# Sums of squares of the incoming x from block Gram matrices on TensorE, with FFN input and sum in one PSUM bank

## What was changed

The four squares of a tile of incoming x (rows of 1024 values with an accumulated sum) leave ScalarE. In their place each of the projection's 32 matmuls is followed by one with the same stationary block of xT_s that also takes this block as its moving operand. Eight of these, over the channels, accumulate a 128x128 Gram matrix in pb[7]; its diagonal holds the sums of squares of 128 tokens. VectorE multiplies each of the four matrices by the identity and adds up along the row (accum_out). In the input phase the FFN sum moves from pb[7] to the second half of pb[6], whose first half holds the FFN input, so ffn_in also waits until the sum before has been read. The output phase keeps its banks. The variance now waits for the new semaphore v_gr, and the wait of the x1 adds for the squares goes.

```diff
--- before.py
+++ after.py
@@ -127,6 +127,8 @@
     r1_s = r12_s[:, 0:NCH * ME // 2].bitcast(BF16).rearrange("p (c n) -> p c n", n=ME)
     r2_s = r12_s[:, NCH * ME // 2:].bitcast(BF16).rearrange("p (c n) -> p c n", n=D)
     ob_s = r12_s[:, NCH * ME // 2:].rearrange("p (s n) -> p s n", n=D)
+    gj_s = x2w_s[:].rearrange("p b n -> p (b n)").bitcast(BF16)[:, 0:512].rearrange(
+        "p (b n) -> p b n", n=128)
     wqf_s = r12_s[:, 0:NCH * D].rearrange("p (c n) -> p c n", n=D)
     h_s = hbuf_s[:].bitcast(BF16).rearrange("p (h n) -> p h n", n=256)
     px_s = hbuf_s[:, 0:D]
@@ -144,7 +146,7 @@
              "p_xt", "s_xt", "v_xt", "ld_wq", "ld_wk", "ld_wkT", "ld_wt", "ld_wqc", "d_wqc",
              "v_ones", "v_const", "v_wqab", "v_wmz", "p_mean", "v_win", "s_wm", "v_wm", "v_wqc",
              "p_weff", "v_weffx", "p_wefft", "v_weff", "p_wg", "v_wg", "p_y0", "v_y0",
-             "p_pj", "v_pj", "v_t0", "v_var0", "s_ln0", "s_r0", "s_sq", "v_st", "p_tr", "s_sT",
+             "p_pj", "v_pj", "v_gr", "v_t0", "v_var0", "s_ln0", "s_r0", "s_sq", "v_st", "p_tr", "s_sT",
              "v_h", "p_dg", "s_g", "p_wg1", "v_xw", "p_x1", "v_x1", "v_t1", "v_var1",
              "s_ln1", "s_r1", "s_ri", "v_sc", "p_rr", "s_rr",
              "v_pm", "p_tp", "v_mx", "v_mc", "v_nb", "v_nd", "p_bc", "v_sub", "s_exp", "v_dn",
@@ -189,9 +191,6 @@
     sq_end, n_sq = {}, 0
     for si in range(nseq):
         for k in range(-1, NT + 3):
-            if k + 1 < NT:
-                n_sq += 4
-                sq_end["a", si, k + 1] = n_sq
             if 0 <= k - 2 < NT:
                 n_sq += 4
                 sq_end["b", si, k - 2] = n_sq
@@ -320,19 +319,22 @@
         e.wait_ge(S["v_wg"], 2)
         e.wait_ge(S["ld_row64"], 16)
 
-        def ffn_in(f):
+        def ffn_in(f, apart):
             e.wait_ge(S["v_st"], f + 1)
             e.wait_ge(S["s_sT"], f)
+            if not apart:
+                e.wait_ge(S["s_g"], 2 * f)
             for b in range(2):
                 mm = e.matmul(pb[6][:, blk(b)], st_s[:, f % 2, b].rearrange("p h n -> p (h n)"),
                               eyeb_s[:], start=True, stop=True)
             mm.then_inc(S["p_tr"], 1)
 
-        def ffn_sum(f):
+        def ffn_sum(f, apart):
             e.wait_ge(S["s_g"], 2 * f)
+            sums = pb[7][:, 0:256] if apart else pb[6][:, 256:512]
             for h in range(FI):
                 e.wait_ge(S["v_h"], FI * f + h + 1)
-                e.matmul(pb[7][:, 0:256], w2d_s[:, h, :], h_s[:, (FI * f + h) % NHS, :],
+                e.matmul(sums, w2d_s[:, h, :], h_s[:, (FI * f + h) % NHS, :],
                          start=(h == 0), stop=(h == FI - 1)).then_inc(S["p_dg"], 1)
 
         def turn(t):
@@ -374,13 +376,17 @@
                     e.wait_ge(S["v_pj"], 2 * q)
                     if k > 0:
                         e.wait_ge(S["v_st"], fidx(si, 0, k))
+                    e.wait_ge(S["v_gr"], 4 * q)
                     for b in range(4):
                         for c in range(NCH):
-                            mm = e.matmul(pb[4][:, b * NA:(b + 1) * NA], xT_s[:, k, c, blk(b)],
+                            e.matmul(pb[4][:, b * NA:(b + 1) * NA], xT_s[:, k, c, blk(b)],
                                           wa_s[:, c, :], start=(c == 0), stop=(c == NCH - 1))
+                            mm = e.matmul(pb[7][:, blk(b)], xT_s[:, k, c, blk(b)],
+                                          xT_s[:, k, c, blk(b)], start=(c == 0),
+                                          stop=(c == NCH - 1))
                     mm.then_inc(S["p_pj"], 1)
                 if 0 <= k - 1 < NT:
-                    ffn_in(fidx(si, 0, k - 1))
+                    ffn_in(fidx(si, 0, k - 1), False)
                 if si == 0 and k + 1 < NT:
                     turn(k + 1)
                 if 0 <= k - 2 < NT:
@@ -393,7 +399,7 @@
                                       wx_s[0:65, D:D + NA], start=True, stop=True)
                     mm.then_inc(S["p_wg1"], 1)
                 if 0 <= k - 1 < NT:
-                    ffn_sum(fidx(si, 0, k - 1))
+                    ffn_sum(fidx(si, 0, k - 1), False)
                 if 0 <= k - 2 < NT:
                     t = k - 2
                     for u in range(8):
@@ -571,7 +577,7 @@
                 if 0 <= k - 2:
                     outputs(si, k - 2, 1)
                 if 0 <= k - 1 < NT:
-                    ffn_in(fidx(si, 1, k - 1))
+                    ffn_in(fidx(si, 1, k - 1), True)
                 if k < NT:
                     products(si, k, 1)
                 if 0 <= k - 2:
@@ -581,7 +587,7 @@
                 if 0 <= k - 2:
                     outputs(si, k - 2, 3)
                 if 0 <= k - 1 < NT:
-                    ffn_sum(fidx(si, 1, k - 1))
+                    ffn_sum(fidx(si, 1, k - 1), True)
                 if k < NT:
                     products(si, k, 3)
                 if 0 <= k - 1 < NT:
@@ -737,8 +743,15 @@
                     e.tensor_tensor(out=stats["t0"][:, blocks(t)], in0=xs_s[:, blocks(t), 0],
                                     in1=xs_s[:, blocks(t), 0], op=ALU.mult).then_inc(
                         S["v_t0"], 1)
+                    e.wait_ge(S["v_gr"], 4 * q)
+                    for b in range(4):
+                        nb = 4 * t + b
+                        e.scalar_tensor_tensor(out=gj_s[:, b, :], in0=pb[7][:, blk(b)], scalar=1.0,
+                                               in1=eyef_s[:], op0=ALU.mult, op1=ALU.mult,
+                                               accum_out=stats["ss0"][:, nb:nb + 1]).then_inc(
+                            S["v_gr"], 1)
                     e.wait_ge(S["v_t0"], q + 1)
-                    e.wait_ge(S["s_sq"], sq_end["a", si, t])
+                    e.wait_ge(S["v_gr"], 4 * q + 4)
                     e.scalar_tensor_tensor(out=stats["t0"][:, blocks(t)],
                                            in0=stats["t0"][:, blocks(t)], scalar=-1.0 / D,
                                            in1=stats["ss0"][:, blocks(t)], op0=ALU.mult,
@@ -1055,11 +1067,12 @@
             e.activation(out=sT_s[:, f % 2, :], in_=pb[6][:, 0:256], func=AF.Identity,
                          bias=chan_s[:, 0:1], scale=1.0).then_inc(S["s_sT"], 1)
 
-        def ffn_out(f, dst):
+        def ffn_out(f, dst, apart):
             e.wait_ge(S["p_dg"], FI * (f + 1))
-            e.activation(out=dst[:, 0:256], in_=pb[7][0:64, 0:256], func=AF.Identity,
+            sums = pb[7][:, 0:256] if apart else pb[6][:, 256:512]
+            e.activation(out=dst[:, 0:256], in_=sums[0:64, :], func=AF.Identity,
                          bias=kap_s[0:64, 0:1], scale=1.0).then_inc(S["s_g"], 1)
-            e.activation(out=dst[:, 256:512], in_=pb[7][64:128, 0:256], func=AF.Identity,
+            e.activation(out=dst[:, 256:512], in_=sums[64:128, :], func=AF.Identity,
                          bias=kap_s[64:128, 0:1], scale=1.0).then_inc(S["s_g"], 1)
 
         def turned_out(t):
@@ -1090,13 +1103,9 @@
                     turned_out(k + 1)
                 if 0 <= k < NT:
                     ln_exp("t0", "r0", k, "v_var0", "s_ln0", "s_r0", si * NT + k)
-                if k + 1 < NT:
-                    e.wait_ge(S["ld_xN%d" % (k + 1)], 16 * (si + 1))
-                    for b in range(4):
-                        square(sq_end["a", si, k + 1] - 4 + b, 4 * (k + 1) + b, "ss0")
                 if 0 <= k - 1 < NT:
                     t = k - 1
-                    ffn_out(fidx(si, 0, t), gte_s[0:64, t * TT:(t + 1) * TT])
+                    ffn_out(fidx(si, 0, t), gte_s[0:64, t * TT:(t + 1) * TT], False)
                 if 0 <= k - 2 < NT:
                     t = k - 2
                     for b in range(4):
@@ -1140,7 +1149,7 @@
                 if k > 0:
                     if k > 1:
                         e.wait_ge(S["p_o"], 8 * (si * NT + k - 1))
-                    ffn_out(fidx(si, 1, k - 1), go_s)
+                    ffn_out(fidx(si, 1, k - 1), go_s, True)
                 if k < NT:
                     sq(k, 3)
 
```

## What the kernel has to compute

```python
def _layernorm(x, axis=-1, eps=1e-5):
    m = jnp.mean(x, axis=axis, keepdims=True)
    v = jnp.var(x, axis=axis, keepdims=True)
    return (x - m) / jnp.sqrt(v + eps)

def _L0_ffn_ref(x, Win, bin_, W1, b1, W2, b2, Wout, bout):   # 64 channels, 16 inner units each
    s = jnp.einsum('btd,dm->btm', x, Win) + bin_
    h = jax.nn.relu(s[..., None] * W1 + b1)
    g = jnp.einsum('btmh,mh->btm', h, W2) + b2
    return jnp.einsum('btm,md->btd', g, Wout) + bout

x = L0_attn_hidden_states                       # 16 x 4096 x 1024, float32
x = x + 0.5 * _L0_ffn_ref(_layernorm(x), ...)   # the input phase
x = x + _L0_attn_ref(_layernorm(x), ...)        # additive attention, pooled queries and keys
x = x + 0.5 * _L0_ffn_ref(_layernorm(x), ...)   # the output phase
```

## Baseline

| | before |
|---|---|
| time, median of 3 runs | 1010.5 us (1009.74 to 1011.83) |
| the profiled execution | 1008.25 us, span of its slowest core 1006.7 us |
| spans of the eight cores | 1002.8 to 1006.7 us |
| mean granted TensorE clock, by core | 0.799 to 0.805 |
| busy share: TensorE, VectorE, ScalarE | 73%, 55%, 34% |
| squares on ScalarE (192 of 1024 columns) | 202.9 us busy, 1057 ns each |
| core 7, 560 to 600 us (input phase of sequence 1): TensorE, VectorE, ScalarE busy | 31.32, 31.04, 32.60 us of 40, clock 0.59 |
| core 7, 760 to 1000 us (output phase): the same | 218.62, 138.62, 59.15 us of 240, clock 0.97 |

### Its profile

How to read it: one execution, slowest core, us unless ns; L and a number is a source line. 1 busy time by engine, 2 the same in 40 slices (tenths; PEclk the granted TensorE clock), 3 DMA queues, 4 the chain that set the end, 5 groups by cost and what they waited for, 6 DMA issues and landing times.

```text
span 1006.7 us, 16412 instructions; the slowest of 8 cores (1002.8 to 1006.7 us)
## 1 busy us (share of the span) xinstructions
PE 735.5 (73%) x5198; PEld 361.9 (36%) x5198; DVE 558.6 (55%) x1531; ACT 340.0 (34%) x675; POOL 29.3 (3%) x41
## 2 busy tenths in 40 slices
PE   0367777645459999999985778655449999999995
PEld 0154534213324444444432333213324444444441
DVE  3527577742242256666665687763242246666666
ACT  0458687430001122222223788550001123222221
POOL 1000000000000000000000100000000000000000
PEclk9977776655569999999995555556568999999996
DMA  5999780004300414888899990000700001222224
GB/s 166 173 181 169 124 141 1 1 1 79 90 1 1 64 22 106 172 172 167 173 181 213 160 165 2 1 0 15 154 1 1 1 2 63 98 91 85 85 84 167
DMA packets 37447, 89.88 MB, mean 89 GB/s; under 512 B 3506, under 2 KB 11954, under 8 KB 36724
## 3 DMA queue, kind: packets, MB, share of 16 engines
q0 software_dynamic: 25632, 44.34, 30.8%
q1 hardware_dynamic: 11732, 44.50, 11.9%
HBM read 97.51 MB, written 35.65 MB: 132 GB/s over the span
## 4 chain that ended last, share of the span: by engine, by line
PE 59%; DVE 17%; issue 10%; ACT 8%; DMA 3%; DVEq 1%; POOLq 1%; ACTq 0%; POOL 0%; SPq 0%
PE pb L548 22%; PE pb L335 8%; PE pb L513 6%; DVE xN_s L782 6%; ACT junk_s L1040 5%; PE pb L564 3%; PE pb L555 3%; PE pb L403 3%; DVE hbuf_s L691 2%; PE pb L433 2%; DMA wxt_s<-woutT_l 2%; PE pb L551 2%; PE pb L491 1%; PE pb L458 1%; DVE r_s L989 1%
## 5 line engine op out<-in xcount | busy, mean ns | idle before, releaser
L1040 ACT ACTIVATE junk_s<-xN_s 128x1024 bf16<-128x1024 bf16 x192 | 202.9, 1057 | 256.0 <-DVE xN_s L935 218.9
L548 PE MATMUL pb<-m_s,xT_s 128*128 128x512 bf16 x1024 | 257.7, 380 | 1.2 <-DVE mg_s L925 1.2
L935 DVE SCALAR_TENSOR_TENSOR xN_s<-pb,stat_r,xN_s 128x512 bf16<-128x512 f32 x128 | 96.0, 750 | 134.8 <-PE pb L555 134.8
L335 PE MATMUL pb<-hbuf_s,w2d_s 128*128 128x256 bf16 x512 | 118.0, 315 | 34.8 <-DVE hbuf_s L691 34.7
L691 DVE TENSOR_SCALAR hbuf_s<-sT_s,inner_s,nb_s 128x256 bf16<-128x256 bf16 x512 | 136.5, 346 | 8.4 <-ACT sT_s L1055 8.4
L548 PEld LDWEIGHTS pb<-m_s,xT_s 128*128 128x128 bf16 x1024 | 95.8, 97 | 121.0 <-issue 13.3
L551 PE MATMUL pb<-m_s,xT_s 128*128 128x66 bf16 x512 | 99.0, 193 | 0.0
L782 DVE TENSOR_TENSOR xN_s<-pb,xN_s 128x512 bf16<-128x512 f32 x128 | 83.4, 687 | 13.8 <-PE pb L403 10.5
L335 PEld LDWEIGHTS pb<-hbuf_s,w2d_s 128*128 128x128 bf16 x512 | 50.0, 100 | 104.8 <-issue 93.6
L403 PE MATMUL pb<-wx_s,gte_s 65*128 65x512 bf16 x128 | 66.5, 543 | 25.8 <-DVE xN_s L782 24.8
L989 DVE TENSOR_TENSOR r_s<-pb,xN_s 128x512 f32<-128x512 f32 x128 | 81.5, 680 | 6.6 <-PE pb L564 5.1
(11 more groups left out here) (179 smaller groups left out, 667.2 us busy)
## 6 DMA issues: line engine op xcount, KB each, us to landing
out<-r_s SPq DMA_DIRECT2D x64, 512.0 KB, 3.3
xN_s<-xN POOLq DMA_DIRECT2D x16, 1024.0 KB, 23.6
xT_s<-xT POOLq DMA_DIRECT2D x8, 1024.0 KB, 16.6
r_s<-wqT_l SPq DMA_DIRECT2D x1, 4096.0 KB, 16.6
r_s<-wkT_l POOLq DMA_DIRECT2D x2, 2048.0 KB, 29.4
r_s<-wq_l POOLq DMA_DIRECT2D x2, 2048.0 KB, 16.6
m_s<-wk_l POOLq DMA_DIRECT2D x2, 2048.0 KB, 15.9
r_s<-wt_l POOLq DMA_DIRECT2D x2, 2048.0 KB, 24.3
```

The costliest lines, as they stand in the source:

```text
L335: e.matmul(pb[7][:, 0:256], w2d_s[:, h, :], h_s[:, (FI * f + h) % NHS, :], start=(h == 0), stop=(h == FI - 1)).then_inc(S["p_dg"], 1)
L548: e.matmul(out[:], xT_s[:, k, c, blk(b)], m_s[:, c, half(v)], start=(c == 0), stop=False)
L935: e.scalar_tensor_tensor(out=xN_s[:, nb, half(v)], in0=pb[pair + v][:], scalar=stats["r1"][:, nb:nb + 1], in1=xN_s[:, nb, half(v)], op0=AL ...
L1040: e.activation(out=junk_s[:], in_=xN_s[:, nb, :], func=AF.Square, bias=0.0, scale=1.0, accum_out=stats[key][:, nb:nb + 1]).then_inc(S["s_s ...
```

## Forecast, written ahead of the run

The prediction took the input phase's tile-to-tile loop of waits as the bound: 21 us in sequence 0 plus 27 us in sequence 1, less 4 to 5 us from filling, sum 43 us, giving 1052 us, range 1034 to 1067.

## Timing with the edit

New time over old: 1.0384, so slower.

| | before | changed |
|---|---|---|
| time, median | 1011.2 us | 1050.8 us |
| ratio, 95% interval | | 1.0384 (1.0362 to 1.0406) |
| the profiled execution | 1008.25 us | 1050.7 us |
| spans of the eight cores | 1002.8 to 1006.7 us | 1041.4 to 1049.2 us |
| mean granted TensorE clock, by core | 0.799 to 0.805 | 0.807 to 0.816 |

What follows compares the result with a forecast made beforehand.

Steps and rivals of the forecast that it cites:

- The squares taken away: ScalarE's four squares of x a tile fill idle time in steady tiles; only pipeline filling gives back 4 to 5 us.
- The Gram matmuls, 2.5 to 3 us a tile: 32 added 128-column matmuls in the projection block lie on the input-phase loop: 2.5 to 3 us, 2.7 in the sum.
- The diagonal sums, 1.2 us less 0.5 us of slack: Four VectorE sums before variance and inner products: some 1.2 us a tile, 0.5 us of slack subtracted in sequence 1.
- The sum by sequences: Input phases: sequence 0 adds 2.6 us a tile, 21 us; sequence 1 3.4 us, 27 us; filling returns 4 to 5.
- The shared bank: FFN sum sharing the FFN input's bank in the input phase adds no wait, as the sum is read long before.
- The strongest case for the other side: Denser block keeps TensorE's fast clock all phase, VectorE's share hides: 1009 us; chances 0.03 faster, 0.03 within 0.2%.

## Afterwards

### Why the prediction was right, and which of its terms were off

**Cause.** The kernel became slower by 39.6 us because 32 Gram matmuls a tile were put into the projection block, in front of the FFN input's transposes and of VectorE's copy. In the loop of a tile everything waits for this block: from its start to VectorE's copy of its result passed 2.47 us before and 5.20 us in the longest tile of the changed kernel, 2.48 and 4.85 us on average of the steady tiles of sequence 1. The tile grew from 14.5 to 17.0 us on average. With the matmuls but without the diagonal sums the kernel took 1039.5 us, 28.2 us more than before; with seven of eight of them gone and all sums kept, 1015.6 us. The same work at another place, between the x1 matmuls and with the sums in VectorE's wait for the squares of x1, took 1006.5 us against 1012.4 us of the kernel before. So it is the place of the work, and not its amount, that made the kernel slower: what was added cost 45 us against the 1005.8 us of the kernel with the squares left out, and the squares gave 5.5 us back. Part of what the better place gives comes from TensorE's clock, granted at 0.82 there against 0.70 in the changed kernel's steady tiles; how much, no run shows.

**The squares taken away were worth little, as forecast.** The prediction held that ScalarE's four squares a tile, 67.6 us of busy time in all, filled idle time in steady tiles, and that only the filling of the pipeline would give 4 to 5 us back. With them left out and nothing put in, the kernel took 1005.8 us, 5.5 us less. Input phase 0 became 3.9 us shorter, 3.1 us of it before the first adds of x1. Another 2.5 us came in input phase 1, 2.0 of them in its filling, which the prediction had not counted; the rest of the kernel was 1.3 us longer.

**The Gram matmuls, 2.5 to 3 us a tile.** The prediction's sum took 2.7 us. Measured from the projection's start to VectorE's copy, the growth was 2.73 us in the longest tile and 2.4 us on average. The way there was less good. The prediction scaled the 2.37 us of 32 matmuls of 82 columns by the columns, which gives 3.7 us at the lower clock. But such a block is 31 spacings and one end: in the changed kernel a pair of 82 and 128 columns starts every 0.175 us, which is 210 columns at 1.2 GHz, so a Gram matmul adds 0.107 us and 32 of them 3.4 us. The rise of the clock, which the prediction forecast, gave back 0.7 us in the longest tile and 1.0 us on average. It rose inside the longer block, after 14 to 26 of its 31 spacings, and from there pairs start 0.09 us apart. The Trainium skill, "TensorE: Matmul & The Clock Gate", section "Part 1: The HAM clock gate", says that TensorE runs at half clock by default and that activity releases it; the rise inside the unbroken block agrees. The same section also gives a matmul's spacing at the low clock as its columns over 1.2 GHz, and the 0.175 us a pair agree.

**The diagonal sums, 1.2 us less 0.5 us of slack.** The prediction priced the four sums at 1.2 us and let VectorE's 0.5 us of waiting before the inner products hide a part. The 1.2 us were too many: four sums take 0.85 us, since each starts 0.21 us after the one before although its record lasts 285 ns. The slack was there, but the longer block used it up. With the Gram matmuls and no sums the inner products began 0.92 us after the copy, against 1.51 us before the change; with the sums they began 1.76 us after it. So the sums came on top in full: from 1039.5 us without them to 1050.8 us with them is 11.3 us, 0.7 us a tile of sixteen. In sequence 0 they also delay VectorE's evacuation of the transposes.

**The sum by sequences.** The prediction added 21 us less 4 to 5 in sequence 0 and 27 us in sequence 1. Measured by the ends of the input phases (medians of the cores) against the kernel with the squares left out, what was added cost 20.4 us in input phase 0, where the prediction had 21 us, and the squares gave 3.9 us back there, where it had 4 to 5. So the 16.5 us of that phase come out part by part and not by luck. In input phase 1 what was added cost 23.6 us in place of 27, because the Gram matmuls and the sums were both priced too high and the stretch from the inner products to the adds of x1 became 0.1 us a tile shorter, and the squares gave back 2.5 us for which the prediction had nothing. That leaves 21.1 us, so the term of sequence 1 was over a quarter too large. The two phases make 37.6 us against 43 us of the sum. The forecast of 1052 us lies 43 us over 1009 us, and the kernel before took 1010.5 us in the measurement ahead of the change and 1011.2 us beside it. So the nearness of 1052 to 1050.8 us is in part luck, as a base that was too low met a sum that was too large.

**The shared bank added no wait.** The prediction held that the FFN sum can share a bank with the FFN input for nothing, as the sum is read long before. With this part of the change alone the kernel took 1010.2 us, 0.9989 (0.9960 to 1.0018) of before. The sum is read 6.6 us ahead of the next FFN input.

**The strongest case for the other side** was that the denser block would keep TensorE at its fast clock for the whole phase. In steady tiles the granted clock rose only from 0.56 to 0.70 (80 us of the slowest core of each kernel). The block still began at the lower level in each of the forty steady tiles, its first pairs about 0.175 us apart. Ahead of it TensorE ran x1 matmuls one or two at a time with waits of 0.2 to 0.8 us for VectorE between them. Where the Gram matmuls filled those waits, the clock was 0.82, the projection block took 1.40 us and the loss was gone. So denser work does raise the clock, but where the change put it the rise gave back 1.0 us of 3.4 us a tile.

### What to carry to other kernels

Moving work off an engine gains only what that engine holds up. Here 67.6 us of ScalarE's busy time were worth 5.5 us, because the loop of a tile ran through other waits. Before work is given to a new engine, find the stretches where that engine waits for another one inside the loop and put the work there, a few instructions at a time; against the kernel without the squares, the same matmuls cost 33.7 us in front of the loop's next consumer, and between the x1 matmuls no cost can be seen, the sums included (0.9949 of before against 0.9937). Only where the pipeline fills, without x1 matmuls to stand behind, did they still cost 3 us in one sequence. Price a block of matmuls by their spacing, not by the length of the block over its columns, and an accumulating VectorE operation by the distance between starts, not by its record.

### What the runs showed of the hardware

More matmuls made the others faster. With Gram matmuls in TensorE's waits, 504 matmuls in 80 us took 59.67 us of busy time at a granted clock of 0.82, where 341 matmuls had taken 62.35 us at 0.56 before the change, and the projection block went from 2.37 to 1.40 us.

The time of that kernel, 1006.5 us against 1012.4 us before, is for the most part no gain from the clock: leaving the squares out and adding nothing gave 1005.8 us against 1011.3 us. A steady tile of sequence 1 took 14.1 us at the higher clock, against 14.5 us before and 14.4 us with the squares left out, but the filling of that sequence, 3 us longer than before, used this up.

A sum along the row that VectorE adds up while it multiplies (accum_out, 128x128 f32 from PSUM) has a record of 285 ns, but four in a row start 0.21 us apart.
